# Spreading masked low-rank results: two single-pass products from a split operand in place of one fp32 product

### What does this kernel compute?

```python
B_sel, A_sel = B[adapter_ids], A[adapter_ids]
Bx  = einsum('bni,bri->bnr', x, B_sel)        # 16 numbers per token
h0  = einsum('bnr,bor->bno', Bx, A_sel)
g   = h0 @ (gate_w * gate_s).T                # 1376 wide
u   = h0 @ (up_w * up_s).T
out = x + (silu(g) * u) @ (down_w * down_s).T
```

### Which lines change?

um is split like the other operands: ScalarE copies a high part (`um_high`), VectorE subtracts to get a low part (`um_low`), and `spread_u` makes two fp32r products that accumulate. The product moves from behind step 2 to behind step 3, `w_high` and `w_low` from step 2 to step 4 of the group. On GpSimd `x_low` now stands ahead of `part_slots`. All four 0/1 matrices are held in fp32r, and two small tiles (`row_of_chunk`, `warm`) are laid over others.

```diff
@@ -109,9 +109,11 @@
         batch_no, key_no = kf[:, COLS:COLS + 1], kf[:, COLS + 1:COLS + 2]
         adapter_of_row, half_of_row = kf[:, COLS + 2:COLS + 3], kf[:, COLS + 3:COLS + 4]
         kb = sb("sel_consts", [P, 4 * P], BF16)
-        ks = sb("sums", [P, 2 * P], F32)
-        kr = sb("selectors", [P, 2 * P], F32R)
-        row_of_chunk = sb("row_of_chunk", [NC, NC * P], F32)
+        kr = sb("selectors", [P, 4 * P], F32R)
+
+        def selector(n):
+            return kr[:, n * P:(n + 1) * P]
+
 
         silu = sb("silu", [P, 2, CW], F32)
 
@@ -160,11 +162,13 @@
         xt_hi = sb("xt_hi", [P, XW], F32R)
         xt_lo = sb("xt_lo", [P, XW], F32R)
         um = sb("um", [P, GT], F32)
+        um_hi, um_lo = sb("um_hi", [P, GT], F32R), sb("um_lo", [P, GT], F32R)
         w = sb("w", [P, 2, GT], F32R)
         w_slot = sb("w_slot", [P, 2, SLOTS, GT], F32R)
         first_w = [w_slot[:, 0, 0, :], w_slot[:, 0, 1, :]]
         h = sb("h", [P, 2, CW], F32)
-        warm = sb("warm", [P, CW], BF16)
+        row_of_chunk = h[0:NC, 0, 0:NC * P]
+        warm = xr[:, X_RING * XW - CW // 2:].bitcast(BF16)
 
         bank = [ctx.enter_context(nc.psum_tensor(f"bank{n}", [P, CW], F32)) for n in range(8)]
         gate_ps, up_ps = [bank[0], bank[2]], [bank[1], bank[3]]
@@ -191,6 +195,7 @@
         ag_in = [sem("ag_in0"), sem("ag_in1")]
         xt_hi_ready, xt_split = sem("xt_hi_ready"), sem("xt_split")
         u_ready, um_ready = sem("u_ready"), sem("um_ready")
+        um_hi_ready, um_split = sem("um_hi_ready"), sem("um_split")
         w_ready, w_hi_ready, w_copied = sem("w_ready"), sem("w_hi_ready"), sem("w_copied")
         parts_ready = sem("parts_ready")
         gu_ready, silu_ready, h_ready = sem("gu_ready"), sem("silu_ready"), sem("h_ready")
@@ -250,7 +255,7 @@
             sp.dma_start(ids_row, ids.rearrange("(o b) -> o b", o=1).to_broadcast([P, NB])).then_inc(ids_in, 16)
             sp.dma_start(ids_col[:, :], ids.rearrange("(b o) -> b o", o=1)).then_inc(ids_in, 16)
             sp.dma_start(kf[:, :], sort_consts).then_inc(sort_consts_in, 16)
-            sp.dma_start(row_of_chunk[:, :], row_consts).then_inc(scales_in, 16)
+            sp.dma_start(row_of_chunk, row_consts).then_inc(scales_in, 16)
             sp.dma_start(scale_rows, s_gu).then_inc(scales_in, 16)
             sp.dma_start(b_f, lora_b).then_inc(b_in, 16)
             sp.dma_start(kb[:, :], sel_consts).then_inc(consts_in, 16)
@@ -389,17 +394,17 @@
             ag_low(5)
             copy_b(2)
             pool.wait_ge(masks_ready, 3)
+            x_low(2)
             part_slots(1)
-            x_low(2)
             for g in range(1, NG):
                 if g + 2 < NG:
                     copy_b(g + 2)
                 if FIRST_COPY <= g + 1 < NG:
                     copy_ag(g + 1)
+                if g + 2 < NG:
+                    x_low(g + 2)
                 if g + 1 < NG:
                     part_slots(g + 1)
-                if g + 2 < NG:
-                    x_low(g + 2)
 
         @block.scalar
         def _(act):
@@ -427,6 +432,11 @@
                 act.wait_ge(x_loaded[g % X_RING], x_loads(g))
                 reached(act, u_ready, g)
                 copy(xt_hi[:, :], x_slot(g)).then_inc(xt_hi_ready, 1)
+
+            def um_high(g):
+                act.wait_ge(um_ready, g + 1)
+                reached(act, w_ready, g - 1)
+                copy(um_hi[:, :], um[:, :]).then_inc(um_hi_ready, 1)
 
             def w_high(g):
                 if g == 0:
@@ -479,12 +489,13 @@
             ag_high(5)
             take_gate(0, 4)
             sel_copy(2)
+            um_high(1)
             split_high(0, 4)
+            take_gate(0, 5)
+            split_high(0, 5)
             w_high(1)
             x_high(2)
-            take_gate(0, 5)
             sel_copy(3)
-            split_high(0, 5)
             sel_copy(4)
             sel_copy(5)
 
@@ -492,6 +503,8 @@
                 for c in range(NS):
                     take_gate(g, c)
                     if c == 2 and g + 1 < NG:
+                        um_high(g + 1)
+                    if c == 4 and g + 1 < NG:
                         w_high(g + 1)
                     if c == 3 and g + 2 < NG:
                         x_high(g + 2)
@@ -516,7 +529,7 @@
                 instruction.then_inc(sort_step, 1)
                 dve.wait_ge(sort_step, steps[0])
 
-            nc.vector.memset(warm[:, :], 0.0).then_inc(warm_ready, 1)
+            nc.vector.memset(warm, 0.0).then_inc(warm_ready, 1)
             dve.wait_ge(ids_in, 32)
             nc.vector.tensor_scalar(slot_row, ids_row, SLOTS - 1, None, ALU.bitwise_and)
             then(nc.vector.tensor_scalar(slot_col[:, :], ids_col[:, :], SLOTS - 1, None, ALU.bitwise_and))
@@ -543,8 +556,7 @@
 
             def take_consts():
                 dve.wait_ge(consts_in, 16)
-                nc.vector.tensor_copy(ks[:, :], kb[:, 0:SELHI * P])
-                nc.vector.tensor_copy(kr[:, :], kb[:, SELHI * P:4 * P]).then_inc(consts_ready, 1)
+                nc.vector.tensor_copy(kr[:, :], kb[:, :]).then_inc(consts_ready, 1)
 
             def find_routes():
                 dve.wait_ge(order_ready, 1)
@@ -576,8 +588,13 @@
             def mask_u(g):
                 mask = adapter_mask[:, g * PER:(g + 1) * PER].unsqueeze(2).to_broadcast([P, PER, TOK])
                 dve.wait_ge(u_ready, g + 1)
+                reached(dve, um_hi_ready, g - 1)
+                nc.vector.tensor_tensor(by_batch(um[:, :]), by_batch(u_ps), mask, ALU.mult).then_inc(um_ready, 1)
+
+            def um_low(g):
+                dve.wait_ge(um_hi_ready, g)
                 reached(dve, w_ready, g - 1)
-                nc.vector.tensor_tensor(by_batch(um[:, :]), by_batch(u_ps), mask, ALU.mult).then_inc(um_ready, 1)
+                nc.vector.tensor_tensor(um_lo[:, :], um[:, :], um_hi[:, :], ALU.subtract).then_inc(um_split, 1)
 
             def w_low(g):
                 dve.wait_ge(w_hi_ready, g + 1)
@@ -630,9 +647,10 @@
             mask_u(1)
             make_h(0, 4)
             split_low(0, 4)
-            w_low(1)
+            um_low(1)
             make_h(0, 5)
             split_low(0, 5)
+            w_low(1)
 
             for g in range(1, NG):
                 for c in range(NS):
@@ -649,6 +667,8 @@
                         finish_y(g - 1, 2)
                     split_low(g, c)
                     if c == 2 and g + 1 < NG:
+                        um_low(g + 1)
+                    if c == 4 and g + 1 < NG:
                         w_low(g + 1)
             finish_y(NG - 2, 3)
             for c in range(DC):
@@ -698,8 +718,8 @@
                 pe.wait_ge(ag_lo_ready, n + 1)
                 reached(pe, sel_copied, n)
                 dst = sel_ps[:, 0:w_width(n)]
-                nc.tensor.matmul(dst, kr[:, 0:P], ag_hi[:, ag_columns(n)], start=True, stop=False)
-                nc.tensor.matmul(dst, kr[:, P:2 * P], ag_lo[:, ag_columns(n)], start=False, stop=True).then_inc(sel_ready, 1)
+                nc.tensor.matmul(dst, selector(SELHI), ag_hi[:, ag_columns(n)], start=True, stop=False)
+                nc.tensor.matmul(dst, selector(SELLO), ag_lo[:, ag_columns(n)], start=False, stop=True).then_inc(sel_ready, 1)
 
             def down_ranks(g, route):
                 def products(parts, rows, copied=True):
@@ -722,15 +742,17 @@
                     products([b_lo, b_hi], P)
 
             def spread_u(g, route):
-                pe.wait_ge(um_ready, g + 1)
+                pe.wait_ge(um_split, g)
                 pe.wait_ge(w_copied, g)
                 if g == 1:
                     pe.wait_ge(sel_copied, 3)
                     pe.wait_ge(consts_ready, 1)
                 with pe.If(route[1] == 0):
-                    nc.tensor.matmul(w_ps, ks[0:UW, 0:P], um[0:UW, :], start=True, stop=True).then_inc(w_ready, 1)
+                    nc.tensor.matmul(w_ps, selector(SUM_SLOT)[0:UW, :], um_lo[0:UW, :], start=True, stop=False)
+                    nc.tensor.matmul(w_ps, selector(SUM_SLOT)[0:UW, :], um_hi[0:UW, :], start=False, stop=True).then_inc(w_ready, 1)
                 with pe.Else():
-                    nc.tensor.matmul(w_ps, ks[:, P:2 * P], um[:, :], start=True, stop=True).then_inc(w_ready, 1)
+                    nc.tensor.matmul(w_ps, selector(SUM_ALL), um_lo[:, :], start=True, stop=False)
+                    nc.tensor.matmul(w_ps, selector(SUM_ALL), um_hi[:, :], start=False, stop=True).then_inc(w_ready, 1)
 
             def gate_up(g, c, route):
                 s = g * NS + c
@@ -815,7 +837,7 @@
 
             pe.wait_ge(warm_ready, 1)
             for _ in range(WARMUP):
-                nc.tensor.matmul(bank[6][:, :], warm[:, 0:P], warm[:, :], start=True, stop=True)
+                nc.tensor.matmul(bank[6][:, :], warm[:, 0:P], warm, start=True, stop=True)
             for n in range(2 * NC):
                 broadcast_scales(n)
             sort_products()
@@ -837,8 +859,8 @@
             down_ranks(1, route_of(1))
```

(4 more changed lines are left out.)

### Where does the old version spend its time?

One profiled execution on the slowest core, in us unless ns is written; L12 is line 12 of the kernel. 1 busy time (PEld: TensorE's weight loads), 2 busy tenths in 40 slices (PEclk: granted clock), 3 DMA queues, 4 the chain that ended last, 5 costly groups with the idle time before them and its releaser, 6 DMA issues.

```text
span 335.5 us, 6614 instructions
## 1 busy us (share of the span) xinstructions
PE 296.7 (88%) x2138; PEld 272.8 (81%) x2138; DVE 193.0 (58%) x321; ACT 140.2 (42%) x246; POOL 111.1 (33%) x97
## 2 busy tenths in 40 slices
PE   4498658658999999999999999999999999799994
PEld 1146548538989899998989898999998988799993
DVE  0214042233777675768687768575868676747731
ACT  2041142352454454444544544454553635345500
POOL 4006423460617061707070706071615243201000
PEclk9557696987999999999999999999999999899998
DMA  5986800199873738363635365446645463520222
GB/s 164 409 266 221 265 0 0 52 191 208 186 269 91 259 95 226 89 241 93 230 113 215 115 193 171 159 115 178 177 154 186 130 157 96 172 65 7 63 66 59
DMA packets 43831, 51.55 MB, mean 154 GB/s; under 512 B 7574, under 2 KB 39705, under 8 KB 41212
## 3 DMA queue, kind: packets, MB, share of 16 engines
q0 software_dynamic: 4272, 28.81, 25.5%
q1 hardware_dynamic: 37740, 20.98, 24.3%
q10 hardware_dynamic: 1760, 0.92, 1.0%
HBM read 17.78 MB, written 8.39 MB: 78 GB/s over the span
## 4 chain that ended last, share of the span: by engine, by line
PE 85%; issue 6%; DMA 3%; ACT 2%; DVE 1%; POOL 1%; SPq 0%; POOLq 0%; DVEq 0%
PE bank L811 52%; PE bank L744 18%; PE bank L711 6%; DMA ag<-s_gu_dram 3%; PE bank L671 3%; PE bank L731 2%; PE bank L688 2%; POOL ag_lo L331 1%; ACT ag_all L407 1%; PE bank L701 1%; ACT silu L445 0%; ACT h_split L407 0%; ACT ag_hi L407 0%; DVE ag L573 0%; PE bank L702 0%
## 5 line engine op out<-in xcount | busy, mean ns | idle before, releaser
L811 PE MATMUL bank<-h_split,down_t 128*128 128x256 f32 (+1 forms) x1408 | 187.1, 286 | 0.9 <-issue 0.7
L811 PEld LDWEIGHTS bank<-h_split,down_t 128*128 128x128 f32 (+1 forms) x1408 | 177.1, 192 | 5.4 <-issue 5.1
L599 DVE TENSOR_TENSOR h_split<-h,h_split 128x512 fp32r<-128x512 f32 x96 | 87.2, 908 | 37.3 <-ACT h_split L407 37.3
L594 DVE TENSOR_TENSOR h<-silu,bank 128x512 f32<-128x512 f32 x96 | 61.4, 639 | 65.7 <-ACT silu L445 65.1
L407 ACT ACTIVATE h_split<-h 128x512 fp32r<-128x512 f32 x96 | 57.1, 595 | 76.9 <-DVE h L594 76.9
L445 ACT ACTIVATE silu<-bank 128x512 f32<-128x512 f32 x96 | 53.4, 556 | 69.4 <-PE bank L744 69.4
L338 POOL TENSOR_TENSOR w_slot<-w,slot_mask 128x1024 fp32r<-128x1024 f32 x15 | 28.7, 1912 | 147.1 <-DVE w L588 147.1
L327 POOL TENSOR_TENSOR xt_lo<-x_ring,xt_hi 128x1024 fp32r<-128x1024 f32 x16 | 39.3, 2455 | 20.8 <-ACT xt_hi L407 20.8
L607 DVE SCALAR_TENSOR_TENSOR x_ring<-bank,down_scale,x_ring 128x256 f32<-128x256 f32 x64 | 30.5, 477 | 8.4 <-PE bank L811 8.4
L744 PE MATMUL bank<-w,ag_lo 128*128 128x256 f32 (+1 forms) x154 | 25.4, 283 | 0.1
L744 PEld LDWEIGHTS bank<-w,ag_lo 128*128 128x128 f32 (+1 forms) x154 | 21.0, 188 | 0.7 <-issue 0.6
(11 more groups left out here) (83 smaller groups left out, 232.2 us busy)
## 6 DMA issues: line engine op xcount, KB each, us to landing
ag_lo<-ag_all POOLq DMA_DIRECT2D x7, 1376.0 KB, 7.0
ag_hi<-ag_all POOLq DMA_DIRECT2D x6, 1376.0 KB, 6.9
x_ring<-x_in_dram SPq DMA_DIRECT2D x120, 64.0 KB, 2.1
out_dram<-x_ring SPq DMA_DIRECT2D x120, 64.0 KB, 2.1
h_split<-w_gu_dram POOLq DMA_DIRECT2D x4, 1024.0 KB, 13.6
down_t<-w_down_dram POOLq DMA_DIRECT2D x4, 704.0 KB, 7.0
ag_all<-ag_hi SPq DMA_DIRECT2D x6, 344.0 KB, 7.4
ag_all<-ag_lo SPq DMA_DIRECT2D x6, 344.0 KB, 6.7
```

The source lines that it names most:

```text
L594: nc.vector.tensor_tensor(used(h, s % 2, c), used(silu, s % 2, c), used_ps(up_ps[s % 2], c), ALU.mult).then_inc(h_ready, 1)
L599: nc.vector.tensor_tensor(split_part(g, 1, c), used(h, s % 2, c), split_part(g, 0, c), ALU.subtract).then_inc(lo_ready, 1)
L811: last = nc.tensor.matmul(y_ps[q % 2], down_t[0:size, c, n, :], h_split[0:size, g % 2, part, n, :], start=start, stop=stop)
```

### How fast was the old version?

| | before |
|---|---|
| time, median of 3 runs | 334.35 us (333.8 to 336.39) |
| the profiled execution: time / span | 337.31 us / 335.5 us |
| TensorE matmul busy, share of the span | 296.7 us, 88% |
| VectorE busy | 193.0 us, 58% |
| ScalarE busy | 140.2 us, 42% |
| GpSimd busy | 111.1 us, 33% |
| mean granted TensorE clock | 0.929 |
| chain that ended last: TensorE / issue | 85% / 6% |
| the spreading product (one-slot form), share of that chain | 2% |

### What was expected?

TensorE was taken to bound most of the span (85% of the chain of waits). Losses of 4, 2 and 4 us made +10 us, of which two thirds were taken: 341 us, range 330 to 347.

### What happened to the run time?

New time over old: 1.0373, so slower.

The changed kernel took 347.77 us (median; 346.33 to 348.41) against 335.03 us for the kernel before, a ratio of 1.0373 with a 95% interval of 1.0318 to 1.0429. It is 12.7 us slower. The profiled execution had a span of 346.6 us against 335.5.

A forecast was written before the change was run, and what follows sets the result against it.

The forecast's parts named there:

- The direction: The predicted sign: slower by over 1% at a chance of 0.63, within 1% at 0.2, faster by over 1% at 0.17.
- The fp32 product costs 0.83 us a group and two single passes 0.24, so 8.9 us can be won.: Masked product on TensorE in one-slot groups: 0.83 us becomes 0.24 us, removing 8.9 us over 15 groups.
- The product waits 0.9 us for um's low part.: Behind step 3, TensorE waits 0.9 us for VectorE's subtraction: 0.3 us a group lost, 4 us over 13 groups.
- The late w costs 0.2 us an ordinary group.: At the next group's first product, w's low part arrives at 174.8 against 174.6 due: 0.2 us a group, 2 us.
- the two waits together: Per ordinary group: 0.3 us lost at the product for um's low part, plus 0.2 us at the next group's start.
- Two crossing groups cost 2 us each for the masked copies.: Two groups that cross slots also need GpSimd's masked copies, 1.91 us behind w: about 2 us each, 4 us.
- the sum: All predicted losses added over the kernel: 4, 2 and 4 us, giving +10 us.
- Of +10 us I take two thirds.: The +10 us total was cut to two thirds, since the estimates of arrival chain on each other.
- rule of wait less saving: At the moved product, the loss was taken as TensorE's 0.9 us wait beyond what it saved: 0.3 us a group.
- the first wait: TensorE's wait at the product behind step 3 for um's low part, 0.9 us, 0.3 us a group lost.
- VectorE's 2.89 us beside GpSimd's subtraction: VectorE held 2.89 us at step 3's low split beside GpSimd's `x_low`, now starting some 1.1 us sooner.

### Why was the prediction wrong?

The direction was right, the size was not: 341 us was forecast, with a range up to 347, and 347.8 measured.

The main cause of the loss is the place of w's split, moved from step 2 to step 4 of a group, so late that the next group's first products got it only as they were due, and the masked copies for a crossing group came last. With the split moved to step 3 and nothing else touched, the kernel took 335.2 us against 347.8, a ratio of 0.9994 to the kernel before: the loss is gone. With the fp32 product put back, um unsplit and w's split left late, it still took 346.5 us. So at least 11.3 of the 12.7 us come from the order of work and not from the split product, and the remaining 1.3 us isn't clear of the noise. No run of the changed kernel put back the order of `x_low` and the masked copies on GpSimd, or the product's place behind step 2. Both stand as changed in the kernel of 335.2 us, and in one of 327.8 us with um's low part early as well.

Step by step:

- *The fp32 product costs 0.83 us a group and two single passes 0.24, so 8.9 us can be won.* Mis-sized by a factor of three. Where neither product waits, the chain has 0.63 us for fp32 and 0.43 for two passes (0.31 and 0.12, where 0.12 each was forecast). The extra 0.2 us in the fifteen down products behind it was put down to fp32, but it stands behind two passes too (1.98 us). The saving is 0.2 us, 3 us over 15 groups.
- *The product waits 0.9 us for um's low part.* Right: 0.97 us, and 14.9 us over the 15 groups. But its price wasn't the wait less the saving. Moving that subtraction ahead of a split, which took the wait from 14.9 to 0.6 us, gained 1.8 us with w late and 7.4 us with w early.
- *The late w costs 0.2 us an ordinary group.* The lateness was forecast well, its price was not. Counted from a group's rank products (the products of `down_ranks`, which follow its first gate and up products), the next group's first product began 15.27 us in against 14.65 before, 0.62 us later, where the two waits together were put at 0.5. The price failed in its mechanism: I counted only idle time ahead of the group's first product, and in the changed kernel the one-slot groups show none there. What they show is 0.37 us and more of "issue" between that product and the rank products, where the route is loaded from memory and branched on. The kernel before had this gap too, 0.76 us in such a group and 9.2 us in all against 5.4. So the change didn't add it, and an ordinary group got only some 0.3 us longer (16.1 to 16.3 us); but it was there to be won, and with w's split in step 3 the rank products follow at once and a group takes 15.7 us.
- *Two crossing groups cost 2 us each for the masked copies.* Too small by half. The wait was 1.66 us each, but each stretch ahead of a crossing group was 3.2 us longer and the crossing groups themselves 1.0 and 0.8 us, 8 us in all where 4 were forecast. With w's split in step 3, 2.2 us of each stretch came back.
- *The first group isn't in the sum.* TensorE reached the loop's first rank products 2.1 us later, and the group behind took 1.1 us more. TensorE stood 1.84 us ahead of its first spreading product and then 1.0 us for w, and its mean granted clock from 60 us to those rank products was 0.77 against 0.90 before, so it ran more of that stretch at the lower of its two levels. How much of this is the change isn't shown: the kernel with only w's split moved in the loop has the same code up to there and reached them 1.2 us sooner.
- *Of +10 us I take two thirds.* Nothing in the profile called for this. The whole sum gave 344.4 us, the cut took it down to 341, and 347.8 was measured.

That the gap behind a group's first product goes with w's place is shown. In the kernels whose groups began right behind what they waited for (the kernel before, where it was h of step 4, ended 0.27 us ahead; the changed kernel; the ones with only um's low part early or with the fp32 product in the new places) it added up to 5.4 to 9.2 us, in the four others to 1.6 us or less. I read this as TensorE's lead being gone: as long as products stand ready, the load and the branch run behind them unseen. That reading is argued. The Trainium skill, page "Perfetto Trace Analysis", section "Sequencer Loop", has the sequencer push engine instructions into a queue and execute control instructions in microcode, which fits; no trace here shows that queue.

Even the whole sum came near by luck. It had 6 us for the ordinary groups, at 0.5 us each, where they lost 0.3; 4 us at the crossing groups, where it was 8; and nothing for the first two groups, where it was 3.2. With the saving at its measured 0.2 us instead of 0.59, its own rule of wait less saving would have charged 0.7 us a group for the first wait alone.

The old order hid something as well, and the prediction used it without seeing it: it quoted VectorE's 2.89 us beside GpSimd's subtraction only as a fixed delay. With two passes over one operand in the old places, the product again only 0.2 us shorter, the kernel took 321.6 us against 334.9. VectorE now started its split 0.15 us ahead of GpSimd, where it had been 0.06 us behind, and was done in 0.72 us. So the equality of 335.2 and 335.0 us is partly chance: the move of w freed the group's start of the old delay, and the wait for um took its place. Without both, split product and all, it is 327.8 us.

### What carries over to other kernels?

A wait in the profile is not a price: take away the longest one and see which stands behind it, since 14.9 us were worth 1.8 here and 7.4 once the next one was gone. An operand that came 0.22 us ahead of its use was late already here, where a register load and a branch follow on the same engine; give it slack, and look for "issue" behind the product and not only for idle time ahead of it. When arithmetic and order change together, run the old arithmetic in the new order before judging either. And compare with the old kernel's own waits: a gap that is in both isn't the cause of the difference, but it can be worth more than the change.

### What did the runs show of the hardware?

- VectorE's subtraction of two operands in SBUF (128x512, 0.69 us otherwise) and GpSimd's `x_low` (128x1024, also two operands in SBUF) hold each other up, and the one that starts second pays most. GpSimd first by 0.06 us: 2.89 and 2.39 us. VectorE first by 0.15 us: 0.72 and 2.83 us. VectorE's products that read PSUM (h, 0.67 to 0.69 us) ran beside GpSimd at full speed. The Trainium skill, page "SBUF — State Buffer", section "Who interferes with whom", states that the order of issue decides who blocks and that a `tensor_tensor` with both inputs in SBUF contends with GpSimd's reads; the traces agree. With a product 0.2 us shorter on TensorE the order turned over, and the kernel ran 13.3 us faster. No run moved that order alone.
- Fifteen down products take 1.79 us, and 1.98 us behind the spreading product, whether that is one fp32 product or two single passes.
- An fp32 product of 64x128 weights and 256 columns (two records in the profile) takes 0.63 us on the chain, two fp32r products of the same shape 0.43 us, of which the second adds only 0.12.
- In three of the eight profiled executions TensorE stood once for 1.8 to 2.3 us within the loop with nothing shown to wait for ("issue"), and right behind it the granted clock was lower: 1.84 us and then 0.67 from 290.8 to 296 us in the kernel before; 2.27 us and 0.71 from 153.3 to 156.5 us with um's low part and w's split both early; 1.77 us and 0.66 from 151.4 to 155 us with the fp32 product and w's split in step 3. No run shows what the pause is.
